# Early-fusion kernel: token weight product split over two engines, embedding waits by blocks, new orders

**Profile.** One profiled execution on the slowest core, in us unless ns is written; L12 is line 12 of the kernel. 1 busy time (PEld: TensorE's weight loads), 2 busy tenths in 40 slices (PEclk: granted clock), 3 DMA queues, 4 the chain that ended last, 5 costly groups with the idle time before them and its releaser, 6 DMA issues.

```text
span 651.5 us, 14335 instructions
## 1 busy us (share of the span) xinstructions
PE 591.5 (91%) x5028; PEld 551.3 (85%) x5028; DVE 381.6 (59%) x992; ACT 334.0 (51%) x885; POOL 306.9 (47%) x370
## 2 busy tenths in 40 slices
PE   5999999999999889660999999999999999999991
PEld 4898889789888677440899999999999999999991
DVE  5656675786667777552483754737547375473530
ACT  3687677545657565130462644626446264462520
POOL 5002212113323377605266766677576775757322
PEclk9999999998899997965799999999999999999997
DMA  6991102022201100202627063260633607333012
GB/s 187 303 303 70 42 10 86 4 81 91 97 5 31 51 29 2 87 20 79 228 72 197 9 212 63 81 186 8 226 49 90 177 8 235 40 102 38 9 14 32
DMA packets 44486, 59.49 MB, mean 91 GB/s; under 512 B 5120, under 2 KB 33040, under 8 KB 44432
## 3 DMA queue, kind: packets, MB, share of 16 engines
q1 hardware_dynamic: 36752, 48.94, 24.0%
q0 software_dynamic: 7680, 9.86, 8.9%
HBM read 40.73 MB, written 18.05 MB: 90 GB/s over the span
## 4 chain that ended last, share of the span: by engine, by line
PE 82%; issue 4%; DVE 3%; POOL 3%; DMA 2%; another core or an unknown queue 2%; ACT 2%; SPq 0%; DVEq 0%; POOLq 0%; ACTq 0%
PE ps L1674 46%; PE ps L1723 13%; PE ps L1888 3%; PE ps L1902 3%; PE ps L1847 3%; PE ps L1718 2%; PE ps L1793 2%; PE ps L1883 2%; PE ps L1692 2%; DMA sb_x_in<-in_x 1%; PE ps L1895 1%; PE ps L1863 1%; POOL sb_rounded L874 1%; POOL out_rows L853 1%
## 5 line engine op out<-in xcount | busy, mean ns | idle before, releaser
L1674 PE MATMUL ps<-sb_xe_hi,sb_rounded 128*128 128x320 f32 (+1 forms) x1024 | 212.1, 300 | 0.0
L1674 PEld LDWEIGHTS ps<-sb_xe_hi,sb_rounded 128*128 128x128 f32 x1024 | 167.6, 190 | 3.6 <-issue 2.7
L1674 PE MATMUL ps<-sb_xe_lo,sb_rounded 128*128 128x320 f32 (+1 forms) x512 | 151.6, 296 | 0.0
L1244 DVE TENSOR_TENSOR sb_dec<-ps,sb_gate 128x320 f32<-128x320 f32 (+1 forms) x128 | 58.7, 458 | 70.2 <-ACT sb_gate L996 56.2
L1674 PEld LDWEIGHTS ps<-sb_xe_lo,sb_rounded 128*128 128x128 f32 x512 | 97.4, 190 | 0.0
L1723 PE MATMUL ps<-sb_rounded,sb_h_hi 128*128 128x256 f32 x512 | 94.3, 285 | 0.0
L996 ACT ACTIVATE sb_gate<-ps 128x320 f32<-128x320 f32 (+1 forms) x128 | 52.1, 407 | 76.6 <-PE ps L1674 76.1
L1723 PEld LDWEIGHTS ps<-sb_rounded,sb_h_hi 128*128 128x128 f32 x512 | 78.2, 188 | 0.0
L853 POOL DMA_INDIRECT out_rows<-sb_att,sb_s_token x40 | 61.6, 1541 | 32.0 <-DVE sb_att L1263 25.8
L1723 PE MATMUL ps<-sb_rounded,sb_h_lo 128*128 128x256 f32 x256 | 71.9, 281 | 0.0
L1255 DVE TENSOR_TENSOR sb_h_lo<-sb_dec,sb_h_hi 128x256 fp32r<-128x256 f32 x128 | 68.8, 537 | 0.0
(11 more groups left out here) (187 smaller groups left out, 1101.1 us busy)
## 6 DMA issues: line engine op xcount, KB each, us to landing
sb_x_in<-in_x SPq DMA_DIRECT2D x16, 512.0 KB, 5.0
sb_raw<-in_L_ffn_W SPq DMA_DIRECT2D x16, 512.0 KB
sb_x_in<-in_L_ffn_W SPq DMA_DIRECT2D x16, 512.0 KB
xe_rows<-sb_xr SPq DMA_DIRECT2D x3, 1457.5 KB, 14.5
sb_att<-xe_rows SPq DMA_DIRECT2D x32, 132.5 KB, 2.2
sb_xn<-in_L_ffn_W SPq DMA_DIRECT2D x8, 512.0 KB, 4.0
sb_h<-in_L_ffn_W SPq DMA_DIRECT2D x8, 512.0 KB, 4.7
out_rows<-sb_h SPq DMA_DIRECT2D x16, 128.0 KB, 1.7
```

What stands on the lines that cost most here:

```text
L1244: made(dve.tensor_tensor(dec_flat[:, cols], ps[2 * half + 1][:, 0:width], gate_flat[:, cols], ALU.mult), "dve", s)
L1674: ins = pe.matmul(out_ap, lhs, rhs, start=(i == 0), stop=(i == n - 1))
```

**Starting point.**

| what | before |
|---|---|
| median of 3 runs | 654.87 us |
| lowest, highest | 652.60, 659.71 us |
| profiled execution's own time | 653.25 us |
| its span in the trace | 651.5 us |
| mean granted TensorE clock | 0.951 |
| TensorE matmul busy | 591.5 us (91%) |
| VectorE, ScalarE, GpSimd busy | 381.6, 334.0, 306.9 us |

**Computes.**

```python
h = jnp.einsum('bhid,oi,od->bho', x, tok_weighted_sum, tok_weight)   # x: 4 x 512 x 256 x 4
h = jnp.concatenate([h, txt], axis=1)                               # 4 x 544 x 256
h = h + attention(layernorm(h), Wq, Wk, Wv, Wg1, Wg2, bg2, Wg, g_norm_w, Wo)  # scan over time, 16 heads of 16
h = h + experts(layernorm(h), Wr, W1, W3, W2)                       # top 2 of 8, capacity 1.25
```

**Patch.** The token sum is loaded in two halves, the second one ahead of the token weight and the first half, with a semaphore of its own, and a text load goes first. ScalarE makes the second half of the product in four instructions, one for each value of `d`; VectorE makes the first half alone. The embedding waits for a half tile and for a step of the factor at the block that first uses them. The lists of all five engines are laid out anew.

```diff
@@ -46,146 +46,146 @@
 PE_ORDER = """
-we_turn.0@4 we_turn.1@5 we_turn.2@6 we_turn.3@7 x_turn.0.0.1@4 x_turn.0.0.0@5 x_turn.0.1.1@0 x_turn.0.1.0@6
-g1_turn@7 embed.0.0@4 embed.0.1@5 x_turn.0.2.0@7 x_turn.0.2.1@6 g1_mul@4 x_turn.0.3.0@5 x_turn.0.3.1@1
-embed.0.2@7 xn_turn.0.1@6 xn_turn.0.4@4 embed.0.3@5 v_proj.0.1@6 xn_turn.0.0@4 v_proj.0.4@7 v_proj.0.0@5
...
+we_turn.0@4 we_turn.1@5 we_turn.2@6 we_turn.3@7 x_turn.0.1.0@4 x_turn.0.0.1@5 x_turn.0.1.1@0 x_turn.0.0.0@6
+embed.0.0@7 embed.0.1@4 x_turn.0.3.1@5 x_turn.0.3.0@6 x_turn.0.2.1@7 x_turn.0.2.0@4 embed.0.3@5 g1_turn@6
+xn_turn.0.0@7 embed.0.2@4 xn_turn.0.4@5 xn_turn.0.1@6 v_proj.0.0@7 v_proj.0.4@5 g1_mul@4 v_proj.0.1@7
...
 """
...
 ACT_ORDER = """
-we_turn.0 we_turn.1 we_turn.2 we_turn.3 x_turn.0.0.1 x_turn.0.0.0 x_turn.0.1.0 x_turn.0.1.1 g1_turn embed.0.0
-w5_split.3 w5_split.1 w5_split.2 embed.0.1 x_turn.0.2.0 x_turn.0.2.1 ln1_rsqrt.0.0 g1_mul x_turn.0.3.1
...
+we_prod.1 we_turn.0 we_turn.1 we_turn.2 we_turn.3 x_turn.0.1.0 x_turn.0.0.1 x_turn.0.1.1 x_turn.0.0.0 embed.0.0
+w5_split.4 w5_split.1 w5_split.3 embed.0.1 x_turn.0.3.1 x_turn.0.3.0 x_turn.0.2.1 x_turn.0.2.0 w5_split.2
...
 """
...
 DVE_ORDER = """
-we_prod.0 we_prod.1 we_turn.0 we_turn.1 we_turn.2 we_turn.3 x_turn.0.0.1 x_turn.0.0.0 x_turn.0.1.0 x_turn.0.1.1
-constants ln1_stats.0.4 ln1_stats.1.4 ln1_stats.0.0 w5_split.3 w5_split.1 ln1_stats.0.1 x_turn.0.2.0
...
+we_prod.0 we_turn.0 we_turn.1 we_turn.2 we_turn.3 x_turn.0.1.0 x_turn.0.0.1 x_turn.0.0.0 x_turn.0.1.1 constants
+ln1_stats.0.4 ln1_stats.0.0 w5_split.4 w5_split.1 w5_split.3 ln1_stats.0.1 x_turn.0.3.1 x_turn.0.3.0
...
 """
...
 SP_ORDER = """
-tok_load load_txt.0 load_x.0.1 load_txt.1 decay_load load_x.0.0 last_load w5_load load_x.0.2 load_x.0.3
-rows_init.1 rows_init.0 load_x.1.1 load_x.1.0 zero_rows.0 rows_init.3 load_w13.0 rows_init.2 load_x.1.2
...
+load_txt.1 tok_load.1 tok_load.0 load_x.0.1 load_x.0.0 load_txt.0 last_load w5_load load_x.0.3 load_x.0.2
+rows_init.3 decay_load rows_init.1 load_x.1.1 load_x.1.0 load_w13.0 rows_init.2 rows_init.0 load_x.1.2
...
 """
...
@@ -528,7 +528,7 @@
         out_stored = [[sem(f"out_stored{i}_{c}") for c in range(NC)] for i in range(2)]
         row_out = [sem(f"row_out{i}") for i in range(2)]
         ready = {n: sem(n) for n in (
-            "tok_in", "decay_in", "w5_in", "last_in", "ident_made", "consts_made", "evenodd_made", "wo_scaled",
+            "tok_in", "tok_in1", "decay_in", "w5_in", "last_in", "ident_made", "consts_made", "evenodd_made", "wo_scaled",
             "blank_made", "blanks_out", "rows_added", "first_added", "zero_rows_out", "settled", "floor_made",
             "most_found", "cut_known")}
         chain = {e: sem(f"{e}_chain") for e in ("act", "dve", "pool")}
@@ -714,8 +714,10 @@
             for step in STEPS["sp"]:
                 kind, at = step[0], step[1:]
                 if kind == "tok_load":
-                    sp.dma_start(xn[:, 0:DT, :], tok_sum.rearrange("(h p) i -> p h i", p=P)).then_inc(ready["tok_in"], 16)
-                    sp.dma_start(tokw[:, :, :], tok_weight.rearrange("(h p) d -> p h d", p=P)).then_inc(ready["tok_in"], 16)
+                    hf = at[0]
+                    if hf == 0:
+                        sp.dma_start(tokw[:, :, :], tok_weight.rearrange("(h p) d -> p h d", p=P)).then_inc(ready["tok_in"], 16)
+                    sp.dma_start(xn[:, hf, :], tok_sum[hf * P:(hf + 1) * P, :]).then_inc(ready["tok_in" if hf == 0 else "tok_in1"], 16)
                 elif kind == "w5_load":
                     for n, w in enumerate((wq, wk, wg, wv)):
                         sp.dma_start(raw13_w[n], w.rearrange("(h p) o -> p h o", p=P)).then_inc(ready["w5_in"], 16)
@@ -1011,7 +1013,16 @@
 
             for step in STEPS["act"]:
                 kind, at = step[0], step[1:]
-                if kind == "we_turn":
+                if kind == "we_prod":
+                    hf = at[0]
+                    assert hf == 1
+                    need.once(ready["tok_in"], 32)
+                    need.once(ready["tok_in1"], 16)
+                    of_d = prod[:, hf, :].rearrange("p (i d) -> p i d", d=DP)
+                    for d in range(DP):
+                        ins = act.activation(of_d[:, :, d], xn[:, hf, :], ACT.Copy, scale=tokw[:, hf, d:d + 1])
+                    finish(ins, "act", step)
+                elif kind == "we_turn":
                     n = at[0]
                     need("pe", "we_turn", n)
                     finish(act.activation(we_hi[:, 2 * n:2 * n + 2, :],
@@ -1298,6 +1309,7 @@
                 elif kind == "we_prod":
                     hf = at[0]
                     need.once(ready["tok_in"], 32)
+                    assert hf == 0
                     finish(dve.tensor_tensor(
                         prod[:, hf, :].rearrange("p (i d) -> p i d", d=DP),
                         xn[:, hf, :].rearrange("p (i a) -> p i a", a=1).to_broadcast([P, D, DP]),
@@ -1665,13 +1677,13 @@
             first_wait_credit(pe, "pe")
             need = Needs(pe)
 
-            def three(out_ap, pairs):
+            def three(out_ap, pairs, first=True, last=True):
 
                 n = 3 * len(pairs)
                 i = 0
                 for (a_hi, a_lo), (b_hi, b_lo) in pairs:
                     for lhs, rhs in ((a_hi, b_hi), (a_hi, b_lo), (a_lo, b_hi)):
-                        ins = pe.matmul(out_ap, lhs, rhs, start=(i == 0), stop=(i == n - 1))
+                        ins = pe.matmul(out_ap, lhs, rhs, start=(first and i == 0), stop=(last and i == n - 1))
                         i += 1
                 return ins
 
@@ -1769,8 +1781,8 @@
                 bank = None if kind == "scores" else ps[CELL[step]] if kind in WHOLE_BANK else half_bank(step)
                 if kind == "we_turn":
                     n = at[0]
-                    for hf in range(DT):
-                        need("dve", "we_prod", hf)
+                    need("dve", "we_prod", 0)
+                    need("act", "we_prod", 1)
                     for kk in range(2):
                         for hf in range(DT):
                             ins = pe.transpose(bank[:, (2 * kk + hf) * P:(2 * kk + hf + 1) * P],
@@ -1794,13 +1806,14 @@
                                            x_in[:, n % 2, (4 * q + j) * P:(4 * q + j + 1) * P], ident[:, :])
                 elif kind == "embed":
                     b, c = at
-                    for q in range(2):
-                        need("dve", "x_turn", b, c, q)
-                    for n in range(4):
-                        need("dve", "we_turn", n)
                     r = (CHN * b + c) % 2
-                    ins = three(bank, [((xt_hi[:, r, k, :], xt_lo[:, r, k, :]), (we_hi[:, k, :], we_lo[:, k, :]))
-                                       for k in range(KT)])
+                    for k in range(KT):
+                        if k % 4 == 0:
+                            need("dve", "x_turn", b, c, k // 4)
+                        if k % 2 == 0:
+                            need("dve", "we_turn", k // 2)
+                        ins = three(bank, [((xt_hi[:, r, k, :], xt_lo[:, r, k, :]), (we_hi[:, k, :], we_lo[:, k, :]))],
+                                    k == 0, k == KT - 1)
                 elif kind == "xn_turn":
                     b, c = at
                     r = CH[c]
```

More of the change, by code:

```diff
@@ new lines @@
+x_turn.1.1.0@6 x_turn.1.1.1@5 xn_turn.0.2@1 x_turn.1.0.0@4 xn_turn.0.3@2 x_turn.1.0.1@3 decay_proj.0.1.0@0
+decay_proj.0.0.0@1 gate_proj.0.0.1@6 gate_proj.0.1.1@4 decay_proj.0.0.1@7 k_proj.0.1.0@2 q_proj.0.1.0@6
+q_proj.0.0.1@7 decay_proj.0.1.1@5 k_proj.0.0.0@4 v_proj.0.2@0 gate_proj.0.1.0@5 embed.1.0@1 q_proj.0.0.0@3
+x_turn.1.2.1@5 gate_proj.0.0.0@7 q_proj.0.1.1@0 embed.1.1@1 range_sum.0@7 v_proj.0.3@6 k_proj.0.1.1@4
+x_turn.1.3.1@7 k_proj.0.0.1@3 x_turn.1.3.0@6 x_turn.1.2.0@4 exact.0 k_turn.0.1@5 scores.0.0 k_turn.0.0@7
@@ new lines @@
+k_turn.0.3@5 embed.1.2@4 mix.0.0@7 xn_turn.1.4@6 state.0.0@4 xn_turn.1.0@0 x_turn.2.0.1@1 k_turn.0.2@6
+state.0.1@2 x_turn.2.0.0@4 embed.1.3@7 v_proj.1.0@5 scores.0.2 x_turn.2.1.1@4 state.0.3@6 state.0.2@7
+head_norm.0.0@5 scores.0.1 mix.0.2@7 xn_turn.1.3@4 attn_out.0.0@5 mix.0.1@0 xn_turn.1.2@4 head_norm.0.2@5
+xn_turn.1.1@7 embed.2.0@1 gate_proj.1.0.0@4 decay_proj.1.1.1@6 decay_proj.1.0.1@7 gate_proj.1.1.1@5
+x_turn.2.2.0@4 xn2_turn.0.0@6 decay_proj.1.1.0@7 scores.0.3 decay_proj.1.0.0@5 k_proj.1.1.1@6 v_proj.1.2@4
@@ new lines @@
+gate_proj.1.1.0@7 attn_out.0.2@5 scores.0.4 head_norm.0.1@4 v_proj.1.1@7 mix.0.4@0 k_proj.1.0.1@5 mix.0.3@4
+attn_out.0.1@7 head_norm.0.4@6 q_proj.1.0.1@1 head_norm.0.3@2 gate_proj.1.0.1@3 attn_out.0.4@5 range_sum.1@6
+q_proj.1.1.0@7 attn_out.0.3@4 router.0.0@6 k_proj.1.1.0@5 x_turn.2.2.1@4 x_turn.2.1.0@6 q_proj.1.1.1@0
+v_proj.1.3@5 k_proj.1.0.0@7 q_proj.1.0.0@2 embed.2.1@6 xn2_turn.0.1@5 v_proj.1.4@7 exact.1 router.0.1@4
+k_turn.1.0@5 scores.1.0 xn2_turn.0.2@6 state.1.0@4 k_turn.1.1@7 router.0.2@5 k_turn.1.3@6 xn2_turn.0.3@4
@@ new lines @@
```

(105 more changed lines are left out.)

121 lines of the change are left out of this document (10 added, 111 removed).

**Predicted.** TensorE, busy in 91% of the span, was taken to bound the kernel. The profiled level of 653.25 us plus 0.7 for the start and embedding, the new order falling either way, gave 654 us, range 645.5 to 660.

**After the run.** Slower: a run takes 1.6% more time than it did.

| what | after |
|---|---|
| median of 10 runs | 666.02 us (662.68 to 668.74); before beside it 654.82 us |
| ratio to before | 1.0164, 95% interval 1.0135 to 1.0194 |
| profiled execution's own time, span | 667.11 us, 665.3 us |
| mean granted TensorE clock | 0.941 |
| TensorE matmul busy | 597.1 us (90%) |

The account below looks back on a forecast made before the run.

Parts of the forecast that it names:

- What bounds the kernel: Whole kernel: TensorE, busy in 91% of the span, so the change can win only where it ends TensorE's idle time.
- The start: Token-weight product: halves begin near 4.9 us, ScalarE ends near 6.4, TensorE starts near 6.5, as before; half saved, later issue.
- the 0.65 priced for one further VectorE step: First embedding: its first needed block is now third of VectorE's four turned blocks, so it waits 0.65 us past 13.57.
- The rest is the new order: New engine lists: four added instructions and a moved order may shift ScalarE's 8.39 us stop against GpSimd's scatters, either way.
- ScalarE's stop of 8.39 us near 271 us: Largest loose piece: ScalarE stops ahead of a square whose input TensorE had delivered, while GpSimd issues row scatters.
- The other side that it named: Slightly shifted order lets ScalarE's stop near 271 us fall to about 2 us; kernel near 647 us; faster by over 1%: 0.20.
- a chance of 0.14: Whole kernel: the chance given to its being slower by over 1%; within 1% had 0.66.

**Why the prediction was wrong.**

It forecast 654.0 us within 645.5 to 660; the kernel took 666.02, 1.64% more than before (1.35 to 1.94).

**What bounds the kernel was right.** TensorE is busy in 90% of the span after, 91% before, and every loss found is one of TensorE's time or clock.

**The start: right in kind, three terms too small.** A load was to take 2.47 us from issue to use; the last of the three took 3.25, so the halves began at 5.59 us and not near 4.9. ScalarE's pieces were to take 0.38 us each, by a copy of the same size; writing every fourth element they took 0.58, 2.30 in all. TensorE started at 8.03 us and not near 6.5. The embedding began 2.13 us late. That this is 1.48 of the start plus the 0.65 priced for one further VectorE step is luck: VectorE's four steps began 1.07 us late (13.20 against 12.13), and the third, which the embedding now needs first, ended another 1.07 us late, partly for a wait on ScalarE. With the old start put back in the new lists TensorE began at 6.58 us and the embedding still 1.07 us late. But little of this reached the end: that kernel took 666.29 us, as much as the whole change, though in its profile a wait of 2.6 us for another load came in its place.

**The step that failed is "The rest is the new order", taken as a shift "either way" of one stop.** It priced the order by ScalarE's stop of 8.39 us near 271 us alone. That stop became 6.90 us and explains none of the loss. The main cause is the new lists: the new code with the old lists, its loads first in the queue, took 656.35 us beside 655.39 (ratio 1.0019, 0.9975 to 1.0063), so the lists cost about 10 of the 11.2 us. In the traces TensorE loses it in two places that the prediction did not look at: 7.0 us of progress in the first and 6.4 in the second.

The first is the row scatters of image 0. In GpSimd's new list they stand in one piece of ten, where a mask stood between the eighth and the ninth. Beside them a score product that TensorE ended at 164.32 us was taken up by VectorE only at 167.78; with the scatters held back that step took 0.06 us. TensorE stopped 2.85 us, crept, and fell to half clock (granted clock 0.50, 1.2 GHz) for 10 us. Over the same 300 matmuls it needed 41.9 us instead of 35.0. Holding the scatters until later only moved the stop, to 181 us and 4.47 us, so it goes with them. It is not the length of the piece that makes it: it ended at 168.52, and the ninth scatter was issued at 171.57. What TensorE does beside them may make it, but no run separates that: beside the eight of the kernel before its longest wait was 0.9 us. The length bears on the creeping: split into eight and two, TensorE's matmuls behind the stop waited 1.7 or 1.9 us in all instead of 3.9. Joining the scatters in the kernel before, one entry of one list, cost 3.4 us (ratio 1.0050, 1.0022 to 1.0079), of which a part may be the second place, as its profile had that too.

The second is TensorE's branch past code of the fourth image that runs only on a flag made from the data, and does not run here. TensorE idled 3.88 us around it, while a 16 KB instruction load began only then, and ran at half clock for 13.7 us behind it. 64 instructions that are never executed, placed ahead of it, took the time from 666.02 to 659.74 us, and TensorE passed 225 matmuls instead of 152 between 250 and 270 us. The Trainium skill, "Runtime: NRT & Kernel Launch", section "Instruction fetch mechanics", says that a taken branch whose target lies outside the pages at hand waits for a fetch; the 16 KB load that began at 248.80 us, inside the branch of 3.53 us from 248.06, agrees. In the profiles of all ten kernels (before, after and eight variants) the stop stands where the last such load ahead of the branch was 14.6 us or more back, and is missing where it was 2.8 to 6.5 us back. What makes the load late is open. The place in the code does not decide it by itself: with the same TensorE instructions and only the scatters held, the load came ahead of the branch and there was no stop. Nor is it shown to belong to the new lists: the new code in the old lists had it in its profile, one matmul behind the branch, and padding the kernel before gave 0.9974 (0.9939 to 1.0009).

**What both undone leaves.** Padded, and with image 0's last two scatters moved behind the next layer norm, the new lists come to 1.0036 of before (1.0004 to 1.0067) instead of 1.0164. Against the kernel before as it stands, that is most of the loss: 6.3 us for the padding, and about 2 for the split, whose interval overlaps that of the padding alone (in the trace 4.0, of which the shorter stop is not explained). But padding may win some 1.7 us in the kernel before as well; against that one, 0.9974, the padded and split lists are still some 4 us longer. What is left, and why other engines stop beside the scatters, is open.

**The other side that it named** was a faster kernel, by a shorter stop of ScalarE. A loss from the order, of the same kind and as likely by its own words, had only the range's 6 us and, beyond 1%, a chance of 0.14.

**What to carry to other kernels.**

When a change lays fixed lists out anew, the order is the change: compare the lists for runs of GpSimd scatters that became longer and for what TensorE waits for beside them, and give the range room on the side of a loss. A stop can cost more than its length, since TensorE came back at half clock here (behind 3.88 us of idle time, 6.4 us of progress were lost against the kernel before, 8.4 against the padded one); read the matmul count and the granted clock of a window, not the busy share. And pad the code once with instructions that are never executed, in both kernels, before a loss of a few microseconds is put down to the order.
